# Attention over a history of 200 items: sums in three parts, weights turned ahead of the third, product for two windows at once, first loads issued behind landed ones

### Which function is being tuned?

```python
# target_item (2048, 64), history_sequence (2048, 200, 64), mask (2048, 1, 200) of 0 and 1
# W_q, W_k, W_v (64, 128), W_o (128, 64); all float32
SCALE = 128 ** 0.5
Q = target_item @ W_q
K = jnp.einsum('bld,da->bla', history_sequence, W_k)
V = jnp.einsum('bld,da->bla', history_sequence, W_v)
scores = jnp.einsum('ba,bla->bl', Q, K) / SCALE
scores = scores * mask[:, 0, :].astype(scores.dtype)
attention = jax.nn.relu(scores)
out = jnp.einsum('bl,bla->ba', attention, V)
out = out @ W_o + target_item
```

### What does the change do?

- The sums over the 6 blocks of 32 history columns and the rest run as blocks 0 to 1, 2 to 4, and 5 with the rest, instead of 0 to 2 and 3 to 5 with the rest. The weights of the second batch of a window are turned inside that window, between the second and the third part of the first batch's sums, and not at the head of the next window.
- The sums of a window's two batches are turned together at the end, and the product runs for two windows at once (128 columns, every second window); the add to the target and the store of the last part are 128 columns wide.
- Of the first eight history loads, those from the fourth on are issued only when the load three before has landed.
- VectorE transposes the small rest before the large part, with one semaphore for both. In the end it places half of the last weights, ScalarE the other half.
- `att` is no longer zeroed, `csum_t` is.

```diff
@@ -63,7 +63,7 @@
         w_all = sb("w_all", [P, 2, JS + 1, TILES, GROUPS, 8])
         sums = sb("sums", [P, SU // SQ, 2, SQ])
         picked = sb("picked", [P, 2 * SQ])
-        csum_t = sb("csum_t", [2 * SQ, P])
+        csum_t = sb("csum_t", [2 * SQ, 2, P])
         w_s = sb("w_s", [A, 4, D])
         m_score = sb("m_score", [P, 2, D])
         m_out = sb("m_out", [2 * SQ, 2, 2, D])
...
@@ -128,6 +128,9 @@
                 sp.dma_start(hist[:, 0, 2 * h:2 * h + 2].rearrange("p t r l -> p (t r l)"),
                              history[0, :, h * n:(h + 1) * n]).then_inc(arrived, 16)
             for s in range(1, 2 * STEPS):
+                if s > 2:
+
+                    sp.wait_ge(loaded[(s - 3) // STEPS][(s - 3) % STEPS], 16)
                 load(s, s // STEPS, s % STEPS)
                 if s == 1:
                     load_masks(0)
@@ -149,25 +152,25 @@
             with sp.Fori(1, WINDOWS // 2) as k:
                 window(k * 2, 0, k)
                 window(k * 2 + 1, 1)
-            sp.wait_ge(out_ready, WINDOWS - 1)
-            sp.dma_start(out[:, 0:B // 2 - HALF], tgt_t[:, 0:B // 2 - HALF]).then_inc(out_stored, 16)
-            sp.wait_ge(out_ready, WINDOWS)
-            sp.dma_start(out[:, B // 2 - HALF:], tgt_t[:, B // 2 - HALF:]).then_inc(out_stored, 16)
+            sp.wait_ge(out_ready, WINDOWS // 2 - 1)
+            sp.dma_start(out[:, 0:B // 2 - P], tgt_t[:, 0:B // 2 - P]).then_inc(out_stored, 16)
+            sp.wait_ge(out_ready, WINDOWS // 2)
+            sp.dma_start(out[:, B // 2 - P:], tgt_t[:, B // 2 - P:]).then_inc(out_stored, 16)
             sp.wait_ge(out_stored, 32)
 
         @block.gpsimd
         def _(pool):
             nc.gpsimd.memset(m_out[:], 0.0).then_inc(zeroed, 1)
             nc.gpsimd.memset(g_cols[:], 0.0).then_inc(zeroed, 1)
-            nc.gpsimd.memset(w_all[:], 0.0).then_inc(zeroed, 1)
-            nc.gpsimd.memset(att[:], 0.0).then_inc(att_ready, 1)
+            nc.gpsimd.memset(w_all[:], 0.0).then_inc(w_placed, 1)
+            nc.gpsimd.memset(csum_t[:], 0.0).then_inc(zeroed, 1)
             nc.gpsimd.memset(sums[:, :, 0, :], 0.0).then_inc(sums_read, 1)
             nc.gpsimd.memset(picked[:], 0.0).then_inc(picked_done, 1)
 
             def spread_rest(w):
                 pool.wait_ge(msk_placed, w + 1)
 
-                ge(pool, att_ready, 2 * w + 1)
+                ge(pool, att_ready, 2 * w)
                 rest = msk_f[:, MAIN:L].rearrange("p (o l) -> p o l", o=1).broadcast_to([P, PAIRS, REST])
                 own = const[:, C_OWN:C_OWN + SQ].rearrange("p (o l) -> p o l", l=REST)
                 nc.gpsimd.tensor_tensor(msk_rest[:].rearrange("p (o l) -> p o l", l=REST), rest, own, ALU.mult).then_inc(msk_rest_made, 1)
...
@@ -232,13 +235,13 @@
             def place_mask(w, pair):
                 act.wait_ge(msk_loaded, (pair + 1) * 16)
 
-                act.wait_ge(att_ready, 2 * w + 1)
+                ge(act, att_ready, 2 * w)
                 src = (msk[:, w] if isinstance(w, int) else msk[:, bass.ds(w, 1)].rearrange("p o l -> p (o l)"))
                 nc.scalar.copy(msk_f[:], src).then_inc(msk_placed, 1)
 
-            def place_weights(w, u):
-                act.wait_ge(at_done, 2 * w + u + 2)
-                for g in range(GROUPS):
+            def place_weights(w, u, groups=GROUPS):
+                act.wait_ge(at_done, 2 * w + u + 1)
+                for g in range(groups):
                     rows = slice(g * SQ, (g + 1) * SQ)
 
                     last = nc.scalar.activation(w_all[rows, u, :, :, g].rearrange("p j t r -> p (j t) r"),
@@ -257,21 +260,23 @@
                     act.wait_ge(picked_done, w + 1)
                 nc.scalar.copy(sums[:, :, u, :], ps_c[u][:, 0:SU].rearrange("p (k c) -> p k c", c=SQ)).then_inc(sums_read, 1)
 
-            def read_csum(w):
+            def read_csum(w, p):
 
                 act.wait_ge(csum_done, w + 2)
-                nc.scalar.copy(csum_t[:], ps_turn[0:2 * SQ, 0:P]).then_inc(csum_read, 1)
+                nc.scalar.copy(csum_t[:, p], ps_turn[0:2 * SQ, 0:P]).then_inc(csum_read, 1)
 
             def window(w, p, pair):
-                place_weights(w - 1, 1)
+                last = isinstance(w, int) and w == WINDOWS - 1
                 place_mask(w, pair)
-                if not isinstance(w, int) or 0 < w < WINDOWS - 1:
+                if not (last or isinstance(w, int) and w == 0):
                     place_g(w + 1, 1 - p)
                 read_scores(w, 0)
                 read_sums(w - 1, 1)
                 place_weights(w, 0)
-                read_csum(w - 1)
                 read_scores(w, 1)
+
+                place_weights(w, 1, GROUPS // 2 if last else GROUPS)
+                read_csum(w - 1, 1 - p)
                 read_sums(w, 0)
 
             act.dma_start(const[:], consts).then_inc(const_loaded, 16)
@@ -297,16 +302,15 @@
                 keep_g(3 + n, u, ps, FIRST + k * REMAIN, FIRST + (k + 1) * REMAIN)
             act.wait_ge(g_kept, 6)
             place_g(1, 1)
-            act.wait_ge(zeroed, 3)
+            act.wait_ge(w_placed, 1)
             window(0, 0, 0)
             with act.Fori(0, WINDOWS // 2 - 1) as k:
                 window(k * 2 + 1, 1, k)
                 window(k * 2 + 2, 0, k + 1)
             last = WINDOWS - 1
             window(last, 1, last // 2)
-            place_weights(last, 1)
             read_sums(last, 1)
-            read_csum(last)
+            read_csum(last, 1)
 
         @block.vector
         def _(dve):
@@ -315,16 +319,14 @@
                 dve.wait_ge(loaded[p][s], (k + 1) * 16)
 
                 ge(dve, ctx_done, 2 * w + s // 2)
+                nc.vector.transpose(turned_rest[:, s], hist[:, p * STEPS + s, :, :, MAIN:L])
                 nc.vector.transpose(turned[:, s].rearrange("p n j c -> p n (j c)"),
                                     hist[:, p * STEPS + s].rearrange("p t r l -> p (t r) l")[:, :, 0:MAIN]).then_inc(turned_done, 1)
 
-            def turn_rest(p, s):
-                nc.vector.transpose(turned_rest[:, s], hist[:, p * STEPS + s, :, :, MAIN:L]).then_inc(rest_done, 1)
-
-            def add_target(w):
-                dve.wait_ge(product_done, w + 2)
-                at = slice(w * HALF, (w + 1) * HALF) if isinstance(w, int) else bass.ds(w * HALF, HALF)
-                nc.vector.tensor_tensor(tgt_t[:, at], ps_out[:, 0:HALF], tgt_t[:, at], ALU.add).then_inc(out_ready, 1)
+            def add_target(pair):
+                dve.wait_ge(product_done, pair + 2)
+                at = slice(pair * P, (pair + 1) * P) if isinstance(pair, int) else bass.ds(pair * P, P)
+                nc.vector.tensor_tensor(tgt_t[:, at], ps_out[:, 0:P], tgt_t[:, at], ALU.add).then_inc(out_ready, 1)
 
             def window(k, p):
                 for s in range(STEPS):
@@ -333,19 +335,18 @@
                         for h, arrived in ((0, first_loaded), (1, loaded[0][0])):
                             dve.wait_ge(arrived, 16)
                             n = 2 * PAIRS
-                            last = nc.vector.transpose(turned[:, 0, h * n:(h + 1) * n].rearrange("p n j c -> p n (j c)"),
-                                                       hist[:, 0, 2 * h:2 * h + 2].rearrange("p t r l -> p (t r) l")[:, :, 0:MAIN])
-                        last.then_inc(turned_done, 1)
+                            nc.vector.transpose(turned[:, 0, h * n:(h + 1) * n].rearrange("p n j c -> p n (j c)"),
+                                                hist[:, 0, 2 * h:2 * h + 2].rearrange("p t r l -> p (t r) l")[:, :, 0:MAIN])
+                        nc.vector.transpose(turned_rest[:, 0], hist[:, 0, :, :, MAIN:L]).then_inc(turned_done, 1)
                     else:
                         turn(k, p, s)
-                    turn_rest(p, s)
-                    if s == 0 and (not isinstance(k, int) or k >= 1):
-                        add_target(k * 2 + p - 2)
+                    if p == 1 and s == 1 and (not isinstance(k, int) or k >= 1):
+                        add_target(k - 1)
 
 
             for s in (2, 3):
+                nc.vector.memset(turned_rest[:, s], 0.0)
                 nc.vector.memset(turned[:, s], 0.0).then_inc(turned_done, 1)
-                nc.vector.memset(turned_rest[:, s], 0.0).then_inc(rest_done, 1)
                 if s == 2:
                     dve.wait_ge(m_done, 1)
                     nc.vector.tensor_scalar(m_score[:], ps_out[:, 0:D].rearrange("p (o d) -> p o d", o=1).broadcast_to([P, 2, D]),
@@ -355,8 +356,14 @@
             with dve.Fori(1, WINDOWS // 2) as k:
                 for p in range(2):
                     window(k, p)
-            add_target(WINDOWS - 2)
-            add_target(WINDOWS - 1)
+
+            dve.wait_ge(at_done, 2 * WINDOWS)
+            for g in range(GROUPS // 2, GROUPS):
+                rows = slice(g * SQ, (g + 1) * SQ)
+                last = nc.vector.tensor_scalar(w_all[rows, 1, :, :, g].rearrange("p j t r -> p (j t) r"),
```

(78 more changed lines are left out.)

### What does the profiler show before the change?

How to read it: one execution, slowest core, us unless ns; L and a number is a source line. 1 busy time by engine, 2 the same in 40 slices (tenths; PEclk the granted TensorE clock), 3 DMA queues, 4 the chain that set the end, 5 groups by cost and what they waited for, 6 DMA issues and landing times.

```text
span 271.7 us, 13256 instructions
## 1 busy us (share of the span) xinstructions
PE 235.8 (87%) x5908; PEld 155.9 (57%) x5908; DVE 236.4 (87%) x150; ACT 93.3 (34%) x272; POOL 85.0 (31%) x165
## 2 busy tenths in 40 slices
PE   4769879999989999899888998899889989899985
PEld 3435646766555656565555655556556665556563
DVE  6759998999999998999989998999989999999950
ACT  4630424334133434314233432324343331333331
POOL 9011051423415151331505142150515134051510
PEclk9999999999999999999999999999999999999999
DMA  6999999999999999999999999999999999999610
GB/s 208 417 425 430 426 423 418 424 422 425 430 421 434 424 422 426 424 428 428 422 434 424 426 421 425 426 430 432 424 424 422 428 420 429 428 430 428 279 74 7
DMA packets 11385, 107.90 MB, mean 397 GB/s; under 512 B 1392, under 2 KB 2800, under 8 KB 3312
## 3 DMA queue, kind: packets, MB, share of 16 engines
q1 hardware_dynamic: 11088, 107.22, 94.0%
q10 hardware_dynamic: 288, 0.55, 0.6%
HBM read 107.24 MB, written 0.52 MB: 397 GB/s over the span
## 4 chain that ended last, share of the span: by engine, by line
DMA 72%; PE 20%; SPq 3%; issue 2%; ACT 1%; DVE 0%; ACTq 0%
DMA hist<-history 72%; PE ps_c L379 9%; PE ps_score L371 8%; SPq L115 2%; ACT w_all L244 1%; PE ps_at L406 1%; PE ps_out L434 1%; PE ps_c L395 1%; SPq L128 0%; PE ps_turn L423 0%; SPq L120 0%; ACT sums L258 0%; SPq L124 0%; SPq L123 0%; PE ps_turn L416 0%
## 5 line engine op out<-in xcount | busy, mean ns | idle before, releaser
L318 DVE STREAM_TRANSPOSE turned<-hist 128x3072 f32<-128x3072 f32 x63 | 212.8, 3378 | 22.8 <-DMA hist<-history 20.9
L371 PE MATMUL ps_score<-hist,g_cols 128*32 128x200 f32 x2048 | 99.9, 335 | 16.3 <-DMA hist<-history 14.8
L379 PE MATMUL ps_c<-turned,w_all 128*32 128x256 f32 x1584 | 98.5, 380 | 4.4 <-ACT w_all L244 4.3
L371 PEld LDWEIGHTS ps_score<-hist,g_cols 128*32 128x32 f32 x2048 | 61.4, 109 | 43.4 <-DMA hist<-history 26.5
L379 PEld LDWEIGHTS ps_c<-turned,w_all 128*32 128x32 f32 x1584 | 51.3, 110 | 37.0 <-issue 13.2
L244 ACT ACTIVATE w_all<-ps_at 32x224 f32<-32x224 f32 x132 | 45.9, 348 | 19.3 <-PE ps_at L406 18.1
L181 POOL TENSOR_TENSOR att<-raw,msk_rest 128x32 f32<-128x32 f32 x32 | 8.1, 253 | 99.7 <-ACT raw L251 99.6
L251 ACT COPY raw<-ps_score 128x200 f32<-128x200 f32 x32 | 10.4, 325 | 67.5 <-PE ps_score L371 67.4
L258 ACT COPY sums<-ps_c 128x320 f32<-128x320 f32 x33 | 14.0, 425 | 37.3 <-PE ps_c L395 37.3
L406 PE MATMUL ps_at<-const,att 128*32 128x32 f32 x1848 | 23.2, 199 | 3.5 <-issue 1.4
L406 PEld LDWEIGHTS ps_at<-const,att 128*32 128x32 f32 x1848 | 19.4, 110 | 7.8 <-issue 4.2
(11 more groups left out here) (47 smaller groups left out, 79.7 us busy)
## 6 DMA issues: line engine op xcount, KB each, us to landing
hist<-history SPq DMA_DIRECT2D x63, 1600.0 KB, 18.9
hist<-history SPq DMA_DIRECT2D x2, 800.0 KB, 7.7
msk<-mask SPq DMA_DIRECT2D x8, 200.0 KB, 18.9
out<-tgt_t SPq DMA_DIRECT2D x1, 480.0 KB, 2.6
tgt_t<-target_t ACTq DMA_DIRECT2D x1, 448.0 KB, 4.0
w_s<-weights SPq DMA_DIRECT2D x1, 128.0 KB, 2.6
const<-consts ACTq DMA_DIRECT2D x1, 85.0 KB, 2.7
tgt_t<-target_t SPq DMA_DIRECT2D x1, 64.0 KB, 3.7
```

What stands on the lines that cost most here:

```text
L318: nc.vector.transpose(turned[:, s].rearrange("p n j c -> p n (j c)"), hist[:, p * STEPS + s].rearrange("p t r l -> p (t r) l")[:, :, 0:MAI ...
L371: op = nc.tensor.matmul(ps_score[u][t * COLS:(t + 1) * COLS, 0:L], g_cols[:, p, t, s * PAIRS + r, :], hist[:, p * STEPS + s, t, r], start= ...
L379: nc.tensor.matmul(ps_c[u][t * COLS:(t + 1) * COLS, 0:CU], w_all[:, u, j, t].rearrange("p g r -> p (g r)"), turned[:, 2 * u:2 * u + 2, t * ...
```

### How long did it take before?

| | before |
|---|---|
| median of 3 runs | 272.95 us |
| the profiled execution's own time | 273.47 us |
| its span | 271.7 us |
| PE (TensorE) busy | 235.8 us, 87% |
| DVE (VectorE) busy | 236.4 us, 87% |
| ACT (ScalarE) busy | 93.3 us, 34% |
| POOL (GpSimd) busy | 85.0 us, 31% |
| HBM read and written | 107.24 MB and 0.52 MB, 397 GB/s over the span |
| chain of waits: DMA of hist | 72% |
| chain of waits: PE | 20% |
| TensorE's granted clock | 9 tenths or more in all slices |

### What was expected?

It took history loads to bound the kernel (72% of the chain of waits), leaving the middle unchanged. At the end, 0.95 us saved less about 0.35 and 0.2 given back nets -0.4: 272.5 us, range 270.9 to 273.6.

### Did it help?

About level: a run takes 0.23% less time than it did.

The changed kernel takes 272.01 us (median of 20 runs, 271.35 to 273.12) and the kernel before 272.71 us (median of 20 runs beside it, 271.94 to 273.21). The ratio is 0.9977, 95% interval 0.9969 to 0.9985: faster by 0.7 us. The profiled execution took 271.87 us, its span is 270.1 us; the profiled execution of the kernel before took 273.47 us, 0.76 above the median of its kernel.

The account below looks back on a forecast made before the run.

Parts of the forecast that it names:

- The middle does not change: Steady stretch: no fewer bytes move, so the history loads keep their 429 GB/s at full DMA share and the middle stays.
- The turning of the last weights starts sooner: After the last landing: the transposing matmuls start at about 261.2 us instead of 261.75.
- VectorE late with its share: Late third sums make VectorE's 3.85 us rhythm slip 0.6 us; last transpose 262.0 to 262.5, two placements 0.3 us each.
- the gain up to the last sums: After the last landing: the last sums start at 263.1 us instead of 264.05, so 0.95 us saved.
- What is given back: At the end: the final turn's 64-column loads cost about 0.35 us, the wider product, add and store 0.2.
- The first loads: At the start: shallower queues may close part of the DMA engines' spread, bringing all landings earlier; chance three in ten.

### Why was the prediction right, and where its terms were off?

I predicted 272.5 us with a range of 270.9 to 273.6; it took 272.01 us against 272.71 before. The direction, and the place where the gain arises, were right; several terms were not. The range is 2.7 us wide and reaches past the time before, so that the time fell into it says little. The forecast was also counted from 272.95 us, the median of the first three runs; from 272.71 its gain of 0.4 us gives 272.3.

**The main cause: the last weights are placed by two engines instead of one.** Behind the last load there is a serial path: scores, mask, turning, placement, sums, turn of the sums, product, add, store. ScalarE alone placed the last weights in 1.43 us. Shared, ScalarE takes 0.71 us and VectorE 0.80 at the same time, and the step from the turning to the last sums fell from 2.30 to 1.59 us. With this edit alone the kernel before took 271.88 us (ratio 0.9960, 0.9945 to 0.9976), and the changed kernel without it took 272.91 us beside 272.94 before (ratio 0.9999, 0.9986 to 1.0013). The rest of the change sums to nothing there: an earlier turning of the last weights by 0.59 us, and 0.61 us given back by wider steps. I had expected the greater part elsewhere: of 0.95 us up to the last sums, 0.55 from the earlier turning and 0.40 from the shared placement. It was 0.59 and 0.71.

**The middle does not change: right.** In the 214 us from 36 to 250 both kernels move 426 GB/s at full DMA share, while TensorE's busy time fell from 193.4 to 186.2 us. The fewer products and turns of sums are off the path.

**The turning of the last weights starts sooner: right, and by the size forecast.** It starts 2.90 us behind the last scores instead of 3.49; the forecast was 261.2 instead of 261.75. In the kernel before, whose sums are in two halves, it is enough to move the last product behind the turning: 2.91 us. In the changed kernel the product is out of the way too, but the first part of the sums covers only two of the six blocks, and not three, so the third part must stand behind the turning as well: with it ahead, the turning started 3.21 us behind the scores.

**VectorE late with its share: the step that failed.** I held that the later third sums make VectorE slip and recover too little, so that the last transpose ends at 262.0 to 262.5 us, VectorE's two placements take 0.3 us each, and the gain up to the last sums is 0.95. The slip was there, 1.17 us of idle time at 246.73; the load before landed at 242.01, so with 3.84 us between landings VectorE was some 0.9 us late by estimate, more than the 0.6 that I had:

```profile
246.73 0.31 DVE L322 STREAM_TRANSPOSE turned_rest<-hist 128x128 f32<-128x128 f32 x1 [1.17 <-PE ps_c L404]
246.96 3.33 DVE L323 STREAM_TRANSPOSE turned<-hist 128x3072 f32<-128x3072 f32 x1
...
250.22 0.27 DVE L322 STREAM_TRANSPOSE turned_rest<-hist 128x128 f32<-128x128 f32 x1
```

But the pace between two starts was 3.49 us (246.73 to 250.22) and 3.48 (253.85 to 257.33), not the 3.65 that I got by adding 3.38 and 0.27; only with the add in between was it 3.63 (250.22 to 253.85). The records of neighbours overlap, the small transpose at 250.22 beginning while the large one, 246.96 and 3.33, still runs to 250.29. Against a landing every 3.84 us the slack is some 0.35 us a load and not 0.2, and VectorE was level again by the last load: it took that up at 257.33, TensorE at 257.35. It ended at 260.89, which is 261.80 counted from the kernel before's last scores, and was free when the turned weights came at 260.99. The placements took 0.80 us together and not 0.6, but nothing waited for VectorE's transposes, and the gain up to the last sums was 1.30 us (5.79 to 4.49 behind the last scores).

**What is given back: right in kind, a little larger.** I put 0.35 us on the turn of the sums and 0.2 on product, add and store. The turn cost 0.45 (0.96 to 1.41): its 20 weight loads are 64 columns wide and no longer 32, and one takes 138 ns in the mean instead of 112, in the kernel before and then after:

```profile
L423 PEld LDWEIGHTS ps_turn<-const,sums 128*32 128x32 f32 x32 | 1.2, 112 | 0.7 <-ACT sums L258 0.7
```

```profile
L433 PEld LDWEIGHTS ps_turn<-const,sums 128*64 128x64 f32 x16 | 1.0, 138 | 0.7 <-ACT sums L261 0.7
```

The product cost nothing although it is twice as wide (0.63 to 0.71 us of matmuls, but the whole step from its copy to the add stayed at 1.06), the add 0.07, the store 0.08.
**The first loads: the chance that I gave them did not come true.** I gave three in ten that holding them closes up the DMA engines and brings all landings forward. The kernel before with them held took 272.70 us (ratio 0.9994, 0.9983 to 1.0004), the changed one without the holding 272.13 us (ratio 0.9974, 0.9963 to 0.9986): no gain shows, though up to 0.5 us could hide in these intervals. In the kernel before, the third load's transpose began at 18.59 with the loads held instead of 20.35 us, and nothing clear of the noise was left of it in the timed runs. The profiles alone would have misled: their last scores start anywhere from 257.06 to 258.45 us with loads held, and from 257.34 to 258.26 without. Of the 1.6 us between the two spans, 0.9 is this scatter, and only 0.69 is the change; the profiled execution of the kernel before, 273.47 us, lay 0.76 us above the median, the changed kernel's, 271.87 us, 0.14 below.

**Net.** Forecast -0.4 us from the end, found -0.7 in the medians and -0.69 in the trace. The term that was mis-sized is VectorE's lateness, by way of its pace: it made the gain up to the last sums 0.95 instead of 1.30 us.

### What carries over to other kernels?

When a kernel is bound by its loads, compare two profiles by the distance from the last landing to the end, and not by their spans: that distance agreed to within 0.1 us in kernels with the same ending (12.75 and 12.77; 13.44 and 13.44), where the spans of the latter two were 1.2 us apart. In that ending, share a step among engines that have nothing left to do before reordering the rest, and count what a batched operation costs there: the wider turn saved work where it was free and cost 0.45 us where nothing hid it. Take an engine's pace from start to start of its records, since the durations overlap.

### What did the runs show of the hardware?

With two windows of TensorE's code written out behind the loop, instead of being run in it, and the last product behind the last turning, the kernel before took 274.50 us against 272.92 us. In that trace TensorE stood 2.14 us in the middle of a group of scores waiting for nothing that the profile shows, the instruction queue moved 12 packets and 0.20 MB instead of 7 and 0.11, and the last scores started at 260.45 us, though the data was there by 259.1 (VectorE's transpose of the same load began at 259.13). One packet of instructions was on its way between 256 and 257 us, and the stall began at 256.37; the kernel before has no such packet between 120 and 250 us and one behind. That the stall is a late fetch of instructions fits the packets, but was not tried by itself. The Trainium skill, Runtime: NRT & Kernel Launch, section Instruction fetch mechanics, says that each engine fetches its code through a DMA queue of its own in blocks, and that the cost at a boundary is mostly hidden. Whether the 2.14 us are such a cost is not shown; the DMA engines were by then not full, with the history loads at 30% between 256 and 257 us.

ScalarE and VectorE placed their halves of the same PSUM bank at the same time, in 0.71 and 0.80 us, and ScalarE's two were as fast as two of the four that it does alone in 1.43 us: for ScalarE no cost of sharing shows. For VectorE there is no run to compare with.
